# A transformer layer on eight cores: weight powers taken in a row, maxima split between halves of an addition, half two normalised on ScalarE

## The edit

VectorE takes the weight powers of pieces 1 and 2 in a row ahead of the first maximum of group 1; the largest values of pieces 0 and 1 are taken much later, and the overflow flag after the first product of half two. In group 0 the power of piece 3 goes ahead of the first maximum of group 2, and TensorE computes the scores for that maximum one group later in its program. GpSimd splits the maxima between the two halves of each addition of the magic number, adds the output bias in other places, and computes a shift for the second half of the first norm; ScalarE applies that norm in place of VectorE. The load of the residual input moves ahead of the load of weight piece 1.

```diff
         veps2, rstd2 = sb("veps2", [P, TB]), sb("rstd2", [P, TB])
         eps, std2 = sb("eps", [P, 1]), sb("std2", [P, TH])
-        minus, shift2 = sb("minus", [P, TH]), sb("shift2", [P, 2, TH])
+        minus, shift, shift2 = sb("minus", [P, TH]), sb("shift", [P, 2, TH]), sb("shift2", [P, 2, TH])
...
         gate_full, up_full, sg_ready, f_ready = sem("gate_full"), sem("up_full"), sem("sg_ready"), sem("f_ready")
         fhi_ready, flo_ready, down_full = sem("fhi_ready"), sem("flo_ready"), sem("down_full")
         eps_ready, minus_ready, less_ready, shift_ready = sem("eps_ready"), sem("minus_ready"), sem("less_ready"), sem("shift_ready")
+        second_ready = sem("second_ready")
         std2_ready, inverse2_ready, y_first = sem("std2_ready"), sem("inverse2_ready"), sem("y_first")
         down_out, ysum_ready, st2_ready, mom2_ready = sem("down_out"), sem("ysum_ready"), sem("st2_ready"), sem("mom2_ready")
...
             sp.dma_start(w_k[:, :, P:C], wk[:, :, P:C]).then_inc(k_in[1], 16)
             load_raw(0)
-            load_raw(1)
+            sp.dma_start(resid[:], x.rearrange("(b p) c -> p b c", p=P)).then_inc(x_in, 16)
+            sp.dma_start(b_o[:], bo.partition_broadcast(P)).then_inc(x_in, 16)
             sp.wait_ge(zeros_ready, 1)
             sp.dma_start(q_st[0:RM, 2:G].rearrange("p g h t -> p (g h) t"),
...
                 sp.dma_start(stack[RP:RA, 2:G].rearrange("p g h (b t) -> p (g h b) t", b=TB),
                              rows[RP:RA, :].unsqueeze(1).to_broadcast([RA - RP, 2 * HG * TB, P])).then_inc(mask_loaded, 16)
-            sp.dma_start(resid[:], x.rearrange("(b p) c -> p b c", p=P)).then_inc(x_in, 16)
-            sp.dma_start(b_o[:], bo.partition_broadcast(P)).then_inc(x_in, 16)
             sp.dma_start(b_v[:], bv).then_inc(bv_in, 16)
+            load_raw(1)
             load_raw(2)
             load_raw(3)
...
                 pool.wait_ge(mid_ready[k], 1)
                 pool.tensor_tensor(part[:, k, 2, :], probs[:, 1, k, :], part[:, k, 1, :], ALU.subtract).then_inc(lo_ready[k], 1)
-            def add_magic(piece):
-                for v in range(2):
+            def add_magic(piece, halves=(0, 1)):
+                for v in halves:
                     c = slice(QC // 2 * v, QC // 2 * (v + 1))
                     pool.wait_ge(magic_ready, piece + 1)
...
                     pool.wait_ge(lifted_ready, 2 * piece + v + 1)
                     pool.tensor_tensor(weights(piece)[1][:, c], lifted[:, c], magic[piece % 2][:, c], ALU.subtract).then_inc(rounded, 1)
-            add_magic(0)
-            take_magic(0)
             def add_bias_o(tb):
                 pool.wait_ge(x_in, 32)
                 pool.tensor_tensor(resid[:, tb], resid[:, tb], b_o[:], ALU.add).then_inc(xb_ready, 1)
+            add_magic(0)
+            take_magic(0)
+            add_bias_o(0)
+            add_bias_o(1)
             mid(2)
             lo(2)
...
             take_magic(1)
             for w in range(LG):
-                mask_units(w, 3, probs[:, w % 2, 0:HG, 0:P], [[0, HG]])
                 if w == 0:
                     split_max(w + 1, 0)
-                    add_magic(2 + w)
-                    split_max(w + 1, 1)
-                else:
-                    add_magic(2 + w)
-                    split_max(w + 1, 0)
+                mask_units(w, 3, probs[:, w % 2, 0:HG, 0:P], [[0, HG]])
+                add_magic(2 + w, (0,))
+                split_max(w + 1, 0 if w else 1)
+                add_magic(2 + w, (1,))
                 mask_units(w, 7, probs[:, w % 2, HG:2 * HG, 0:P], [[0, HG]])
                 mask_units(w, 7, probs[:, w % 2, HG:2 * HG, 3 * P:T], [[0, HG]])
...
                 take_magic(2 + w)
                 mask_units(w, 9, in_halves(probs[:, w % 2, 2 * HG:NU, :]), [[0, HG]])
-                add_bias_o(w)
             mask_units(LG, 1, in_halves(probs[:, LG % 2, 0:2, :]), [[0, HG]])
             mask_units(LG, 2, in_quarters(probs[:, LG % 2, 2, :]), [[0, HG]])
             add_magic(NQ - 1)
             take_magic(NQ - 1)
-            add_bias_o(LG)
+            add_bias_o(2)
             mask_units(LG, 8, in_halves(probs[:, LG % 2, 7:9, :]), [[0, HG]])
             mask_units(LG, 9, in_quarters(probs[:, LG % 2, 9, :]), [[0, HG]])
...
                 pool.tensor_tensor(to[:, b], var[:, b], half[:, b], ALU.pow).then_inc(ready, 1)
             take_rstd(0, veps_ready, veps, rstd, rstd_ready)
+            pool.wait_ge(h_ready, TH)
+            add_bias_o(3)
+            f_lo(0, 0)
+            pool.wait_ge(minus_ready, 1)
+            pool.wait_ge(mom_ready, TB)
+            pool.tensor_tensor(shift[:, 0], moments[:, TH:TB, 0], minus[:], ALU.mult).then_inc(less_ready, 1)
             take_rstd(1, veps_ready, veps, rstd, rstd_ready)
-            for ic in range(IC):
+            pool.wait_ge(less_ready, 1)
+            pool.wait_ge(rstd_ready, 2)
+            pool.tensor_tensor(shift[:, 1], shift[:, 0], rstd[:, TH:TB], ALU.mult).then_inc(shift_ready, 1)
+            for ic in range(1, IC):
                 f_lo(0, ic)
             for ic in range(IC):
...
                 if ic == IC - 1:
                     take_rstd(0, veps2_ready, veps2, rstd2, rstd2_ready)
-            pool.wait_ge(minus_ready, 1)
             pool.tensor_tensor(shift2[:, 0], moments2[:, 0:TH, 0], minus[:], ALU.mult).then_inc(less_ready, 1)
-            pool.wait_ge(less_ready, 1)
+            pool.wait_ge(less_ready, 2)
             pool.wait_ge(rstd2_ready, 1)
             pool.tensor_tensor(shift2[:, 1], shift2[:, 0], rstd2[:, 0:TH], ALU.mult).then_inc(shift_ready, 1)
...
                 if 0 < n < 2 * IC - 1:
                     f_hi(*divmod(n - 1, IC))
+                if n == 3:
+                    act.wait_ge(shift_ready, 1)
+                    act.wait_ge(rstd_ready, 2)
+                    for tb in range(TH, TB):
+                        act.activation(resid[:, tb, :], resid[:, tb, :], ACT.Identity, scale=rstd[:, tb:tb + 1],
+                                       bias=shift[:, 1, tb - TH:tb - TH + 1]).then_inc(second_ready, 1)
             f_hi(1, IC - 1)
             act.wait_ge(act_warmed, 2)
             act.activation(act_warm[:], warm[:, 0:TB], ACT.Sqrt).then_inc(act_warmed, 1)
             act.wait_ge(rstd2_ready, 1)
-            act.wait_ge(shift_ready, 1)
+            act.wait_ge(shift_ready, 2)
             for tb in range(TH):
                 act.activation(y_out[:, tb, :], y_sum[:, tb, :], ACT.Identity, scale=rstd2[:, tb:tb + 1],
...
             take_power(1)
             make_magic(1)
-            largest(0)
-            take_max(1, 0)
             take_power(2)
             make_magic(2)
-            largest(1)
+            take_max(1, 0)
             for w in range(LG):
                 for u in range(1, NM):
...
                     invert_group(w - 1)
                     normalize_group(w - 1)
-                if w + 2 < G:
+                if w:
+                    if w + 2 < G:
+                        take_max(w + 2, 0)
+                    take_power(3 + w)
+                    make_magic(3 + w)
+                else:
+                    take_power(3 + w)
+                    make_magic(3 + w)
                     take_max(w + 2, 0)
-                take_power(3 + w)
-                make_magic(3 + w)
             largest(2)
             largest(3)
...
             normalize_group(LG - 1)
             normalize_last(0)
+            largest(0)
             def first_sum(v):
...
                 dve.wait_ge(mom_ready, TH * v + TH)
                 dve.tensor_scalar(veps[:, b], moments[:, b, 1], EPS, None, ALU.add).then_inc(veps_ready, 1)
-            def norm_in(v):
-                dve.wait_ge(rstd_ready, v + 1)
-                for tb in range(TH * v, TH * v + TH):
+            def norm_in():
+                dve.wait_ge(rstd_ready, 1)
+                for tb in range(TH):
                     r = resid[:, tb, :]
                     dve.tensor_scalar(r, r, moments[:, tb, 0:1], rstd[:, tb:tb + 1], ALU.subtract, ALU.mult).then_inc(h_ready, 1)
...
             first_sum(0)
             first_moments(0)
-            norm_in(0)
+            norm_in()
             invert_last(1)
             normalize_last(1)
...
                     first_sum(1)
                     first_moments(1)
-                if ic == 1:
-                    norm_in(1)
                 if ic == 3:
                     largest(NQ - 1)
                 if ic == 4:
                     h_lo(1)
-            flag_overflow()
+            largest(1)
             for ic in range(IC):
                 fuse(1, ic)
+                if ic == 0:
+                    flag_overflow()
                 if ic == 2:
                     sum_out(range(1))
...
                     pe.wait_ge(rest_ready, 4)
                 max_rows(w, 1)
-                if w == 0:
-                    scores_max(1, 0)
+                if w < 2:
+                    scores_max(w + 1, 0)
                 if w == 1:
```

(4 more changed lines are left out.)

## The computation

```python
q, k, v = x @ Wq + bq, x @ Wk + bk, x @ Wv + bv              # 16 heads, 512 tokens
y = softmax(q @ k.T / 4 + causal) @ v
x = layernorm(x + y @ Wo + bo)
fuse = silu(x @ fp8(gate_w) * gate_scale) * (x @ fp8(up_w) * up_scale)    # 256 -> 768
x = layernorm(x + fuse @ fp8(down_w) * down_scale)            # 768 -> 256
```

## Where the time went without the edit

| what | before |
|---|---|
| median time | 104.5 us (103.75 to 104.62, 3 runs) |
| profiled execution, time | 103.86 us |
| its span, slowest core | 102.1 us (cores from 99.7 to 102.1 us) |
| TensorE busy | 83.1 us, 81% |
| VectorE busy | 74.6 us, 73% |
| GpSimd busy | 64.6 us, 63% |
| ScalarE busy | 62.1 us, 61% |
| input of 8.42 MB moved, DMA queue 1 | 34.0% of 16 engines' span |

### One profiled run, no edit

How to read it: one execution, slowest core, us unless ns; L and a number is a source line. 1 busy time by engine, 2 the same in 40 slices (tenths; PEclk the granted TensorE clock), 3 DMA queues, 4 the chain that set the end, 5 groups by cost and what they waited for, 6 DMA issues and landing times. The chain is left out here.

```text
span 102.1 us, 1932 instructions; the slowest of 8 cores (99.7 to 102.1 us)
## 1 busy us (share of the span) xinstructions
PE 83.1 (81%) x690; PEld 55.6 (54%) x690; DVE 74.6 (73%) x141; ACT 62.1 (61%) x114; POOL 64.6 (63%) x103
## 2 busy tenths in 40 slices
PE   5990997899888198994999889999879599999600
PEld 1370844564456074452745464465569399999400
DVE  5586057998999989866499889736539898188381
ACT  0514148552998449876786897879554484455840
POOL 5999000681599838999599699998300854447600
PEclk9999589999999999999999999999999999999985
DMA  0669999983454999940000000000000000000023
GB/s 26 195 122 265 256 133 155 104 210 144 146 172 108 217 220 168 299 137 1 0 0 6 0 0 0 0 6 0 0 0 0 0 0 6 0 0 0 0 100 105
DMA packets 8724, 8.42 MB, mean 82 GB/s; under 512 B 2812, under 2 KB 7692, under 8 KB 8716
## 3 DMA queue, kind: packets, MB, share of 16 engines
q1 hardware_dynamic: 7884, 7.92, 34.0%
q10 hardware_dynamic: 832, 0.40, 1.5%
HBM read 6.30 MB, written 1.57 MB: 77 GB/s over the span
## 5 line engine op out<-in xcount | busy, mean ns | idle before, releaser
L706 DVE TENSOR_REDUCE nmax<-ps 128x2 f32<-128x1024 f32 (+3 forms) x24 | 24.4, 1041 | 4.4 <-PE ps L944 4.2
L507 ACT ACTIVATE probs<-ps 128x512 f32<-128x512 f32 x40 | 22.1, 590 | 8.0 <-PE ps L972 7.6
L972 PE MATMUL ps<-q_st,k_st 98*128 98x256 bf16 (+3 forms) x72 | 13.5, 284 | 1.6 <-ACT q_st L503 0.8
L419 POOL TENSOR_TENSOR f_l<-f_full,f_h 128x256 fp32r<-128x256 f32 x12 | 9.0, 755 | 6.9 <-ACT f_h L568 6.9
L944 PE MATMUL ps<-k_st,q_st 124*128 124x128 bf16 x64 | 10.4, 220 | 2.2 <-DVE nmax L706 2.2
L337 POOL TENSOR_SCALAR_AFFINE_SELECT probs<-probs 128x512 f32<-128x512 f32 x16 | 11.0, 697 | 1.2 <-ACT probs L507 1.2
L371 POOL TENSOR_TENSOR lifted<-w_raw,power 128x384 f32<-128x384 f32 x6 | 5.9, 998 | 8.5 <-DVE power L635 8.5
L943 PE MATMUL ps<-k_st,q_st 98*128 98x384 bf16 (+2 forms) x48 | 10.2, 275 | 0.4 <-ACT k_st L480 0.3
L563 ACT ACTIVATE sgate<-ps,s_gate 128x256 f32<-128x256 f32 x12 | 5.7, 473 | 6.8 <-PE ps L1172 6.7
L972 PEld LDWEIGHTS ps<-q_st,k_st 98*128 98x128 bf16 x72 | 5.6, 97 | 6.0 <-ACT probs L507 1.9
L503 ACT ACTIVATE q_st<-ps 2x1024 bf16<-2x1024 bf16 x8 | 8.0, 1004 | 1.2 <-PE ps L954 1.2
(11 more groups left out here) (123 smaller groups left out, 211.3 us busy)
## 6 DMA issues: line engine op xcount, KB each, us to landing
w_raw<-in_ffn_gate_w SPq DMA_DIRECT2D x2, 384.0 KB, 9.0
w_raw<-in_ffn_up_w SPq DMA_DIRECT2D x2, 384.0 KB, 9.1
q_st<-q_scratch SPq DMA_DIRECT2D x4, 192.0 KB, 5.4
k_st<-k_scratch SPq DMA_DIRECT2D x4, 192.0 KB, 5.8
w_raw<-in_ffn_down_w SPq DMA_DIRECT2D x2, 384.0 KB, 9.4
xT<-in_attn_xT SPq DMA_DIRECT2D x2, 256.0 KB, 5.7
resid<-in_attn_x SPq DMA_DIRECT2D x1, 512.0 KB, 9.7
w_qk<-in_attn_Wq ACTq DMA_DIRECT2D x2, 128.0 KB, 5.3
```

The lines of the kernel that those rows point to most:

```text
L419: pool.tensor_tensor(f_l[:, ic, cols], f_full[:, n % 3], f_h[:, ic, cols].bitcast(F32), ALU.subtract).then_inc(flo_ready, 1)
L507: act.activation(probs[:, w % 2, u, :], ps[:, u % 2, :], ACT.Exp, scale=SCALE).then_inc(exp_done, 1)
L706: dve.tensor_reduce(nmax[:, w % 2, i, heads[0]:heads[-1] + 1], src, AX.X, ALU.max, negate=True).then_inc(max_taken, 1)
L972: m = pe.matmul(ps[:, u % 2, c0:c0 + n], k_st[0:RP, w, h, P * j:P * j + P], q_st[0:RP, w, h, q0:q0 + n], start=True, stop=True)
```

## A guess before measuring

Three waits were taken to bound the kernel: group 0, group 1 and the feed-forward norm. 1.9 + 1.2 + 1.0 = 4.1 us, of which 3.3 us was kept, gave 101.2 us, range 99.6 to 103.4 us.

## On the chip

Change in run time: -5.0%.

The changed kernel took 99.07 us (median of 3 runs, 99.07 to 100.71) against 104.5 us; the ratio to the kernel before is 0.950, with a 95% interval from 0.940 to 0.960. The profiled execution has a span of 97.3 us on its slowest core, core 6 (95.8 to 97.3 us over the cores). In the profile before, the same core 6 had a span of 102.0 us, 0.1 us short of the slowest, so the two timelines of core 6 can be laid side by side.

What follows compares the result with a forecast made beforehand.

Steps and rivals of the forecast that it cites:

- 0.8 us off its sum of 4.1 us: Allowance for group 2 waiting for its stacked keys or ScalarE becoming the limit; 3.3 us of 4.1 us kept.
- the sum of 4.1 us: Whole kernel: 1.9 us for group 0, 1.2 us for group 1 and 1.0 us for the feed-forward norm.
- 1.9 us for the two reductions of 0.94 us: Group 0: taking both out shortens VectorE's row by 1.9 us, and ScalarE's 2.73 us idle time gives all of it back.
- 1.2 us for group 1: Group 1: split starts about 0.97 us sooner, moved bias addition brings more; whole 1.2 us of ScalarE's 1.23 us wait counted.
- 1.0 us for the norm of half two on ScalarE: Feed-forward part: VectorE's 1.54 us norm goes to ScalarE, two operations of about 0.42 us; about 1.0 us is left.
- The way to no gain: New bias additions hold GpSimd, delaying stacks of groups 2 and 3; norm on ScalarE costs what it saves: 105 us.

## Afterwards

### Why the prediction was right in direction and too small

The main cause of the gain is VectorE's row of work in group 0, in front of the maxima of group 1. With the two weight powers taken in a row there and the two reductions moved away, and nothing else changed, the kernel took 100.5 us against 104.42 us. It acts twice. Where the clock did not fall, the stage of group 0 (from the second copy of its maxima rows to the first of group 1) goes from 8.4 to about 6.85 us, because TensorE waits less for the maxima. And on four of eight cores of the profile before, the granted clock fell to 0.50 behind TensorE's pause of 2.05 us, so that the stage took 9.84 to 9.91 us; after the change it is 6.85 to 6.86 us on all eight. Since the slowest core sets the time, a price that only some cores pay is paid in large part: with the pause filled by useless products and all else as before, the stage took 8.39 to 8.40 us on all cores and the kernel 102.98 us against 104.14, with ranges that overlap.

Whether the clock falls behind a pause of this length differs from core to core in these traces: with the loads reordered alone, it fell on three cores, but core 6 had the same 2.05 us and its next projection took 1.08 us, not 2.02. The Trainium skill, page "TensorE: Matmul & The Clock Gate", section "What's actually happening", says that the clock goes by how busy the engine has lately been, and that this watch does not start anew with the kernel; the traces fit it, since the same pause was followed by a fall on some cores and not on others. What decides it for a core was not tried by a run. Behind pauses of 1.18 to 1.28 us in this place, in the two runs that moved the reductions away or put them back, no core fell.

Two steps of the prediction failed, and both made the forecast too small. It put the lower clock of TensorE in group 0 at nothing, without a reason, and this cost 1.45 to 1.5 us on four of eight cores. And it took 0.8 us off its sum of 4.1 us for waits that the changed kernel does not have. Its terms for group 1 and for the norm were each too large, by about 0.8 us. That the sum of 4.1 us comes near the 4.2 us which the stages of core 6 behind the first stacked keys lost is luck, since these errors cancel.

Point by point:

- The prediction took 1.9 us for the two reductions of 0.94 us taken out of VectorE's row. The place and the mechanism were right, the term was mis-sized. The stage without the fall of the clock shrank by 1.55 us, and the reductions alone brought 0.87 us of it (8.40 to 7.53 us), as VectorE then waited 0.80 us for the first scores; with the second power moved into that wait as well, the stage took 6.74 to 6.76 us. The 1.45 to 1.5 us of the lower clock were not in the sum at all. The prediction went by the waits on core 3; there the clock fell near the start, behind a late input, and not in group 0.
- It kept 3.3 of 4.1 us, because group 2 might wait for its stacked keys or ScalarE become the limit. Nothing of this came about. The wait for the keys is real when VectorE's row alone is changed: all eight cores waited for them, 0.24 to 1.64 us, though seven of them made it up within group 1, which took 10.58 to 10.61 us there and 10.64 to 10.66 us before; on core 4, where the clock fell behind the wait, it took 12.07 us. But the change also moves those scores later in TensorE's program, and in the changed kernel TensorE waits for the keys on no core. ScalarE still waits for products in every group, by 0.50 us in group 0 on core 6.
- It took 1.2 us for group 1, from the split of the maxima between the halves of the addition. Group 1 shrank by 0.43 us. The wait of ScalarE of 1.23 us for the rows did go, but the one ahead of the third exponential grew from 0.49 to 1.20 us. By the trace, the scores moved out of group 0 now run there, and the split ahead of them took 0.45 and 0.53 us instead of 0.19 and 0.21, beside a weight power of VectorE that the change put at the same time. This was read from the two traces and not tried by a run. The runs do say where the 0.43 us come from: group 1 took 10.58 to 10.61 us on seven cores with VectorE's row in front of the maxima alone, 10.64 to 10.65 with the loads alone, and 10.22 to 10.23 in the changed kernel with or without the norm on ScalarE. So they came with what is left, GpSimd's order, the later scores and the power moved beside them; no run separates these.
- It took 1.0 us for the norm of half two on ScalarE. The term was mis-sized: with the norm put back on VectorE the stage from the first gate activation to the last transposed copy of half two took 7.12 us against 6.91, so it is worth 0.2 us. ScalarE needs 1.08 us for its two operations, and TensorE waits for them. The timeline of TensorE on core 6 after shows what replaced the 1.31 us that it waited in this stretch before (0.19 and 1.12 us):

```profile
75.13 0.39 PE L1190 MATMUL ps<-hT_h,w_gate 128*128 128x256 f32 x1 [0.66 <-DVE f_full L838]
...
77.72 0.66 PE L1179 MATMUL ps<-ident,resid 128*128 128x128 f32 x4 [0.44 <-ACT resid L593]
```

- Of these two waits, the 0.66 us come from VectorE, and by the trace partly from GpSimd: VectorE's addition of the epsilon to the variances took 0.68 us instead of 0.17, beside the product remainder that GpSimd now takes ahead of the power, and the product behind it came later.

```profile
74.01 0.68 DVE L812 TENSOR_SCALAR veps<-moments 128x2 f32<-128x2 f32 x1
```

- Group 3 gave 0.43 us that the prediction did not have. In the trace before, GpSimd adds an output bias (0.73 us) between its masks, and ScalarE then waits 0.36 us for the products behind them; after, the masks follow one another and this wait is gone. Group 3 took 12.49 to 12.52 us with the loads or VectorE's row changed alone, and 12.06 to 12.08 us with the norm put back, as in the changed kernel. That leaves GpSimd's order as the likely cause; it was not tried alone.
- The way to no gain, with bias additions that hold GpSimd until the residual input lands, did not happen: both ran at 20.29 us without a wait in front of them, and the new order of the loads by itself left the time at a ratio of 1.000 (0.994 to 1.006).

The stages of core 6 add up to 4.5 us, and the medians differ by 5.4 us; the interval of the ratio holds 4.2 to 6.3 us. The start also differed between the two profiles (first stacked keys at 13.4 to 16.4 us over the cores before, 12.5 to 14.1 us after), but it varies under either order of the loads: 13.0 to 14.8 us under the old one, in the run with the pause filled, and 13.0 to 16.3 us under the new one, in the run with the reductions put back. What is left between the two sums is not settled by a run.

### What to carry to other kernels

Where one engine makes TensorE pause, look at the granted clock of every core just behind the pause, not only of the core that the page shows; the pause may cost its length and a stretch at the lower clock, and filling it with spare products tells the two apart. Before work is taken out of a row, see what the next piece in the row would then wait for, and put other needed work there: the reductions alone gave 0.87 us, with the second power in the hole the stage gave 1.65 us. When a stage gets faster, check which later piece waits for a transfer, and move it behind work that is ready.

### What the runs showed of the hardware that was not expected

Two programs in which VectorE's integer power meets GpSimd's addition of two tensors at almost the same moment part by 0.86 us of VectorE's time: 1.41 us for VectorE and 1.94 us for GpSimd's two halves in the kernel before, 0.55 and 2.34 us with the reductions put back, on core 6; the other cores agree within 0.02 us. In these traces it goes with which of the two starts first. In the kernel before GpSimd's second half began at the same time as VectorE's instruction or up to 0.02 us ahead of it, on all eight cores; this half took 0.99 to 1.00 us, and VectorE was delayed. With the reductions put back VectorE began 0.01 to 0.02 us ahead of that half, again on all eight cores; VectorE took 0.54 to 0.55 us, and the half 1.39 us. The Trainium skill, page "SBUF — State Buffer", section "SBUF: two separate sides", says that the two engines share a pair of ports, which, for operations of VectorE that need it, the one that starts first holds for a whole instruction while the other is blocked; the traces agree in that the one that began first kept its length and the other was delayed.

The clock can also fall at the start: on core 3 before, TensorE waited 2.33 us for the second half of the input and ran the eight matrix products behind it in 3.53 us, at a mean granted clock of 0.66 from 9 to 12 us; a core without a fall took 1.99 us for them.
